# Routed outputs of three groups through memory and indirect DMAs instead of one-hot matmuls

### What does this kernel compute?

```python
def routed(x, w_qr, w_kvr, w_q, w_kv, w_out, null_kv, null_token):      # _L0_ffn_ref
    NQ, NK, H, DH = (256, 128, 8, 64)
    b, n, d = x.shape                        # 8, 512, 256; g = 4 groups
    q_logits = jnp.einsum('bnd,gd->bgn', x, w_qr)
    q_top, q_idx = jax.lax.top_k(q_logits, NQ)
    q_scores = jax.nn.sigmoid(q_top)[..., None]
    queries = x[bidx, q_idx]
    kv_logits = jnp.einsum('bnd,gd->bgn', x, w_kvr)
    kv_top, kv_idx = jax.lax.top_k(kv_logits, NK)
    kv_scores = jax.nn.sigmoid(kv_top)[:, :, None, :, None]
    key_values = x[bidx, kv_idx]
    q = jnp.einsum('bgnd,ged->bgne', queries, w_q)
    k, v = jnp.split(jnp.einsum('bgnd,ged->bgne', key_values, w_kv), 2, axis=-1)
    ...
    v = v * kv_scores                        # a null key and value are put in front
    attn = jax.nn.softmax(jnp.einsum('bghid,bghjd->bghij', q, k) * DH ** (-0.5), axis=-1)
    o = jnp.einsum('bghij,bghjd->bghid', attn, v)
    ...
    o = jnp.einsum('bgne,gde->bgnd', o, w_out) * q_scores
    summed = jnp.zeros_like(x).at[b2, flat_idx].add(flat_o)
    counts = jnp.zeros((b, n), x.dtype).at[b2, flat_idx].add(1.0)[..., None]
    meaned = summed / jnp.clip(counts, 1e-05)
    return jnp.where(counts > 0, meaned, null_token)

x = x + attention(conditioned(x))            # dense part, not touched
return x + routed(rotated(x), ...)
```

### What does the change do?

Outputs of groups 0 to 2 are copied unscaled to `o_rows` and stored to `out_rows_g` in memory, with a row of zeros at 256. GpSimd fetches for every token the row at min(place, 256) by four indirect DMAs, and DVE adds it to x1 times `share` (gate times picked, over the count). Only group 3 and the null outputs still go through PSUM. The sums and ranks of comparisons 5 to 7 each stand one place later in group 0, and the weights of groups 2 and 3 are loaded behind the table's store.

```diff
@@ sync
-            for g in range(1, G):
-                sp.dma_start(w_raw[g][:, :], dr["ws"][g]).then_inc(s[f"raw{g}"], 16)
+            sp.wait_ge(s["rows"], 1)
+            for g in range(G - 1):
+                sp.dma_start(out_rows[g][NQ:NQ + 1, :], gate_t[0:1, 0:2, :, :].rearrange("p t g a -> p (t g a)"))\
+                    .then_inc(s["out_rows"], 16)
+            for g in range(1, G):
+                if g == 2:
+                    sp.wait_ge(s["by_token"], 16)
+                sp.wait_ge(s["raw"], 32 + 16 * g)
+                sp.dma_start(w_raw[g][:, :], dr["ws"][g]).then_inc(s["raw"], 16)
+            for g in range(G - 1):
+                sp.wait_ge(s["out_rows"], 16 * (G - 1 + g))
+                sp.wait_ge(s["oq_hi"], 2 * g + 2)
+                sp.dma_start(out_rows[g][0:NQ, :].rearrange("(c p) d -> p c d", p=P), o_rows[:, :, :])\
+                    .then_inc(s["out_rows"], 16)
@@ gpsimd
+            def return_rows(n):
+                pool.wait_ge(s["place_at"], 1)
+                pool.wait_ge(s["out_rows"], 16 * (G + n))
+                need(pool, "added", NT * n)
+                for k in range(NT):
+                    pool.indirect_dma_start(
+                        back[:, k, :], None, out_rows[n],
+                        bass.IndirectOffsetOnAxis(ap=place_at[:, n, k:k + 1], axis=0)).then_inc(s["returned"], 16)
...
                     if n == 0:
                         one_hot(pool, 3)
-                    output_weights(n + 2)
+                        output_weights(2)
+                if n:
+                    return_rows(n - 1)
+                if n == 2:
+                    output_weights(3)
@@ scalar
             def outputs(n, c):
-                need(act, "sum_ps", n)
+                if n:
+                    act.wait_ge(s["out_rows"], 16 * (G - 1 + n))
                 act.wait_ge(s["out_ps"], n * 2 + c + 1)
+                if n < G - 1:
+                    act.activation(o_rows[:, c, :], bank(5 - c)[:, 0:D], ACT.Copy).then_inc(s["oq_hi"], 1)
...
                 exps(n, 0)
+                if n:
+                    outputs(n - 1, 0)
+                    outputs(n - 1, 1)
                 if not more:
                     exps(n, 1)
-                    outputs(n - 1, 0)
                     exps(n, 2)
@@ tensor
                 if not more:
-                    output(n - 1, [0])
+                    output(n - 1)
                     null_outputs()
                     scores(n, 2)
                     scores(n, 3)
-                    output(n - 1, [1])
                     to_keys(n, 0, 0)
                     to_keys(n, 0, 1)
-                    scatter(n - 1, [0])
...
                     weigh(n)
-                    scatter(n - 1, [1])
                     break
...
                 scores(n, 2)
+                for d in range(ND):
+                    turn_rows(n + 1, d)
+                scores(n, 3)
                 if n == 0:
                     earlier_sums(5)
                     logit_row(6)
-                else:
-                    scatter(n - 1)
-                for d in range(ND):
-                    turn_rows(n + 1, d)
-                scores(n, 3)
                 query_proj(n + 1)
-                if n == 0:
-                    earlier_sums(6)
-                    logit_row(7)
...
                 if n == 0:
-                    earlier_sums(7)
+                    earlier_sums(6)
+                    logit_row(7)
...
                 value_proj(n + 1)
-                place_row(n)
                 weigh(n)
+                if n == 0:
+                    earlier_sums(7)
@@ vector
+            def add_rows(n):
+                dve.wait_ge(s["returned"], NT * 16 * (n + 1))
+                need(dve, "added", NT * n)
+                for k in range(NT):
+                    dve.scalar_tensor_tensor(x1[:, k, :], back[:, k, :], share[:, k, n:n + 1], x1[:, k, :],
+                                             ALU.mult, ALU.add).then_inc(s["added"], 1)
...
-                if n == 0:
-                    rank(5)
-                    compare(6)
                 if more:
                     maxima(n, 3)
                     if n == 0:
-                        rank(6)
+                        rank(5)
                         one_hot(dve, 2)
+                        compare(6)
                     reciprocals(n, 1)
                 else:
                     last_probabilities(0)
                     last_probabilities(1)
-                    low_outputs(n - 1, 1)
+                    add_rows(1)
                 if more:
                     turned(n, 0)
                 if n == 0:
                     indices(2)
-                    compare(7)
-                    rank(7)
+                    rank(6)
                 turned(n, 1)
                 if more:
                     values(n + 1)
-                    one_hot_back(n)
+                if n == 0:
+                    compare(7)
                 low_heads(n)
+                if n == 2:
+                    add_rows(0)
+                if n == 0:
+                    rank(7)
                 if not more:
                     one_hot_back(n)
             low_outputs(G - 1, 0)
             low_outputs(G - 1, 1)
+            add_rows(2)
             finish()
```

More of the change, by code:

```diff
@@ L274, in _ @@
                 sp.dma_start(t["raw_first"][:, c * ND * E:(c + 1) * ND * E], dr["ws"][0][:, c * ND * E:(c + 1) * ND * E])\
-                    .then_inc(t[f"raw0{c}"], 16)
+                    .then_inc(t["raw"], 16)
             sp.dma_start(t["wall"][:, :, :], dr["wc"].rearrange("g p n -> p g n")).then_inc(t["wall_loaded"], 16)
@@ L1305, in phase_routed @@
         cnt = sb("cnt", [P, 4, NT])
+        o_rows = sb("o_rows", [P, 2, D])
+        share = sb("share", [P, NT, G])
+        place_at = sb("place_at", [P, G - 1, NT], U32)
         def const(name):
@@ L1319, in phase_routed @@
         by_token = nc.dram_tensor("by_token", (L, RW), F32).ap()
+        out_rows = [nc.dram_tensor(f"out_rows_{g}", (NQ + 1, D), F32).ap() for g in range(G - 1)]
+        back = hot[:, :, :].rearrange("p t n -> p (t n)")[:, 0:NT * D].bitcast(F32).rearrange("p (t d) -> p t d", t=NT)
         def gate(n, c):
@@ L1336, in phase_routed @@
         s = {n: ctx.enter_context(nc.semaphore("c_" + n)) for n in (
-            "raw1", "raw2", "raw3", "x2_ps", "x2_hi", "x2_lo",
+            "x2_ps", "x2_hi", "x2_lo",
             "gates_act", "gates_dve", "row_ps", "compared", "link", "sums_ps", "place",
@@ L1342, in phase_routed @@
             "pT_ps", "pT_ready", "gateT_ps", "gateT_ready", "o_ps", "oT_ready", "oT_lo", "wo_parts", "out_ps", "oq_hi", "oq_lo",
-            "hot_t", "sum_ps", "fin")}
-        for name in ("stored", "raw00", "raw01", "raw02", "wall_loaded"):
+            "out_rows", "place_at", "returned", "added", "hot_t", "sum_ps", "fin")}
+        for name in ("stored", "raw", "wall_loaded"):
             s[name] = t[name]
@@ L1467, in outputs @@
             def outputs(n, c):
-                need(act, "sum_ps", n)
+                if n:
+                    act.wait_ge(s["out_rows"], 16 * (G - 1 + n))
                 act.wait_ge(s["out_ps"], n * 2 + c + 1)
-                act.activation(oq_hi[:, c, :], bank(5 - c)[:, 0:D], ACT.Copy,
-                               scale=gate(n, c)).then_inc(s["oq_hi"], 1)
+                if n < G - 1:
+                    act.activation(o_rows[:, c, :], bank(5 - c)[:, 0:D], ACT.Copy).then_inc(s["oq_hi"], 1)
+                else:
+                    act.activation(oq_hi[:, c, :], bank(5 - c)[:, 0:D], ACT.Copy,
+                                   scale=gate(n, c)).then_inc(s["oq_hi"], 1)
             act.activation(sig[:, :, :], logits[:, :, :], ACT.Tanh, scale=0.5).then_inc(s["gates_act"], 1)
@@ L1510, in _ @@
                 else:
-                    outputs(n - 1, 1)
                     need(act, "o_ps", n * 2)
@@ L1549, in earlier_sums @@
                 need(pe, "place", m - 1 if m < EARLY_RANKS else m)
-                if m in (4, 7):
-                    pe.wait_ge(s["index_ready"], (m - 1) // 3)
+                if m in (4, 6):
+                    pe.wait_ge(s["index_ready"], m // 2 - 1)
                 pe.matmul(bank(RANK_BANKS[m])[:, 0:NT], from_end[:, :], tile_ends[:, :], start=True, stop=False,
@@ L1596, in indices @@
                 pe.wait_ge(s["hot"], 8 * (n + 1))
-                pe.wait_ge(s["place"], (4, 7, 8)[n - 1])
+                pe.wait_ge(s["place"], (4, 6, 8)[n - 1])
                 for c in range(3):
@@ L1610, in turn_rows @@
                     pe.wait_ge(s["v_ready"], n)
-                need(pe, "oq_lo", (n - 2) * 2 + d + 1)
+                need(pe, "oq_hi", (n - 2) * 2 + d + 1)
                 for c in range(3):
@@ L1618, in query_proj @@
                 pe.wait_ge(s["xg_ready"], n * 2 + 2)
-                pe.wait_ge(s[f"raw{n}" if n else "raw00"], 16)
+                pe.wait_ge(s["raw"], 48 + 16 * n)
                 for c in range(2):
```

(47 more changed lines are left out.)

4 lines of the change are left out of this document (removed).

### Where does the old version spend its time?

The page is one execution under the profiler, slowest core; times in us unless marked ns, Lnnn a source line. Parts: engine busy times, 40 slices in busy tenths (PEclk is TensorE's granted clock), DMA queues, the critical chain, the costliest instruction groups (busy, mean ns, idle before and its releaser), DMA issues. The chain is left out here.

```text
span 302.6 us, 4928 instructions; the slowest of 8 cores (294.3 to 302.6 us)
## 1 busy us (share of the span) xinstructions
PE 281.1 (93%) x1812; PEld 212.3 (70%) x1812; DVE 182.0 (60%) x459; ACT 143.2 (47%) x381; POOL 96.4 (32%) x72
## 2 busy tenths in 40 slices
PE   8599959999899999999899999999896999999994
PEld 6346736545454868888797887768676688887784
DVE  4647976777746556544469711587737643746573
ACT  2367665786785142222475722112460264572741
POOL 5426639500000033000026500750517945522200
PEclk9689996999999999999999999799998999999998
DMA  7981230000000093000000000498201000100002
GB/s 154 327 236 50 100 141 0 2 2 1 3 0 0 1 344 145 2 0 0 3 0 0 2 2 0 155 334 347 57 0 44 15 2 18 38 0 0 2 0 72
DMA packets 5431, 19.66 MB, mean 65 GB/s; under 512 B 624, under 2 KB 2416, under 8 KB 4512
## 3 DMA queue, kind: packets, MB, share of 16 engines
q1 hardware_dynamic: 4400, 14.44, 14.4%
q0 software_dynamic: 1008, 4.90, 4.7%
HBM read 18.25 MB, written 1.06 MB: 64 GB/s over the span
## 5 line engine op out<-in xcount | busy, mean ns | idle before, releaser
L966 DVE TENSOR_REDUCE mtok<-ps 128x1 f32<-128x512 f32 x64 | 40.8, 686 | 12.9 <-PE ps L575 12.3
L387 ACT ACTIVATE p_t<-ps 128x512 f32<-128x512 f32 x64 | 34.3, 602 | 15.5 <-PE ps L601 15.4
L601 PE MATMUL ps<-stack_q,stack_k 128*128 128x512 f32 x64 | 26.1, 451 | 3.2 <-DMA stack_q<-mrow 3.0
L575 PE MATMUL ps<-stack_k,stack_q 128*128 128x512 f32 x64 | 25.6, 434 | 0.6 <-DVE mtok L966 0.3
L1462 ACT ACTIVATE p<-ps,fneg 128x129 f32<-128x129 f32 x64 | 22.6, 377 | 6.4 <-DVE fneg L1914 6.4
L1419 POOL TENSOR_TENSOR p<-p,frec 128x1024 f32<-128x1024 f32 x7 | 13.3, 1897 | 36.4 <-DVE frec L1922 36.4
L601 PEld LDWEIGHTS ps<-stack_q,stack_k 128*128 128x128 f32 x64 | 12.5, 202 | 15.3 <-ACT p_t L387 9.9
L1857 DVE SCALAR_TENSOR_TENSOR not_after<-ps,logits,mask_b 128x512 bf16<-128x512 f32 (+3 forms) x32 | 15.5, 546 | 4.9 <-PE ps L1542 4.9
L615 PE MATMUL ps<-p_t,va 128*32 128x512 f32 x128 | 17.0, 604 | 0.4 <-ACT p_t L387 0.3
L1575 PE MATMUL ps<-xg,raw 128*128 128x256 f32 (+1 forms) x96 | 17.1, 331 | 0.0
L575 PEld LDWEIGHTS ps<-stack_k,stack_q 128*128 128x128 f32 x64 | 12.8, 202 | 4.9 <-ACT stack_k L363 1.7
(11 more groups left out here) (298 smaller groups left out, 753.3 us busy)
## 6 DMA issues: line engine op xcount, KB each, us to landing
raw<-in_ws SPq DMA_DIRECT2D x3, 1536.0 KB, 16.1
mlp_raw<-in_wm POOLq DMA_DIRECT2D x3, 1024.0 KB, 5.4
wall<-in_wc SPq DMA_DIRECT2D x1, 2064.0 KB, 12.5
raw_first<-in_ws SPq DMA_DIRECT2D x3, 512.0 KB, 5.8
wa<-in_wa SPq DMA_DIRECT2D x2, 512.0 KB, 7.9
null_v<-in_nv SPq DMA_DIRECT2D x1, 1024.0 KB, 7.2
wb_raw<-in_wb SPq DMA_DIRECT2D x1, 896.0 KB, 11.9
by_token<-p POOLq DMA_DIRECT2D x1, 528.0 KB, 8.8
```

What stands on the lines that cost most here:

```text
L387: act.activation(p_t[:, step % 2, j, :], bank(later_bank(u)), ACT.Exp, scale=0.25)\
L575: pe.matmul(bank(u % 3), stack_q[:, h, c * P:(c + 1) * P], stack_k[:, h // 2, :], start=True, stop=True).then_inc(s["s_ps"], 1)
L601: pe.matmul(bank(later_bank(u)), stack_k[:, h // 2, kt * P:(kt + 1) * P], stack_q[:, h, :], start=True, stop=True).then_inc(s["st_ps"], 1)
L966: dve.tensor_reduce(mtok[:, c, column:column + 1], bank(u % 3), AX, ALU.max).then_inc(s["smax"], 1)
```

### How fast was the old version?

| | us |
|---|---|
| median of 3 runs (lowest 302.97) | 303.67 |
| the profiled execution, its time | 304.51 |
| its slowest core's span | 302.6 |
| spans of the 8 cores | 294.3 to 302.6 |
| PE, DVE, ACT, POOL busy | 281.1, 182.0, 143.2, 96.4 |

### What was expected?

TensorE was taken to bound the kernel from 200 us on. Gains of 7.7 + 3.5 us less losses of 3 + 0.8 + 2.1 + 2.3 us left 3 us net: 300.6 us, range 296.0 to 304.0.

### What happened to the run time?

New time over old: 1.0355, so slower.

The changed kernel takes 315.52 us (median of 4 runs, 311.23 to 316.91) against 303.32 us for the kernel before beside it: a ratio of 1.0355, 95% interval 1.0231 to 1.048. The profiled execution took 315.51 us, with spans of 303.1 to 313.4 us. It was forecast at 300.6 us.

A forecast was written before the change was run, and what follows sets the result against it.

The forecast's parts named there:

- The indirect returns fit into GpSimd's idle time: GpSimd: four issues of indirect returns per group, about 1 us each, were to fit into its idle time.
- The prediction's way to the slower side: GpSimd: return issues, 5 us a group with waits, precede needed probabilities; two groups lose 3 us each, ending at 306 us.
- the late rank: Group 0's last rank ends about 4.5 us behind the value projection, delaying GpSimd's one-hots; TensorE's group 3 index sums stand about 3 us.
- 3.5 us of waits saved in group 0: TensorE, group 0: some 3.5 us to go from waits for gathered rows, the table's one-hots and the last comparison.
- Two of its waits: TensorE, group 0: waits of 0.8 us for the table's one-hots and 1.7 us for the last comparison, among those to shrink.
- the wait for the gathered rows: TensorE, group 0: a 1.6 us wait, to shrink as gathers could start about 2.5 us earlier with weights behind the table store.
- 7.7 us for three scatters and three place rows: TensorE: scatters of groups 0 to 2, about 2.1 us each, and three place rows, 0.44 us each, removed at full length.
- 2.54 - 0.8 = 1.7 us for group 2: Group 2: ScalarE evicts both output tiles before its second exponentials, so about 0.8 us of the scatter's 2.1 us becomes a wait.
- Group 3's own loss: Group 3: output no longer fills the probabilities wait, and DVE has added adds; 2.5 to 3 us counted, 2.3 in the sum.
- the scatter of group 2 count for nothing: TensorE: 2.1 us not gained from removing group 2's scatter, entered as a loss in the sum.

### Why was the prediction wrong?

It forecast 300.6 us, 3 us faster; the kernel became 12.2 us slower (315.52 against 303.32 us, a ratio of 1.0355). By groups, in the mean of the cores, its terms make group 0 shorter by 3.9 us, group 1 longer by 0.5, group 2 shorter by 1.7 and group 3 longer by 2.3 us. Measured were 0.2 us shorter, and 1.7, 0.6 and 8.5 us longer. So 6.2 us of the miss lie in group 3, 3.7 in group 0, 2.3 in group 2 and 1.3 in group 1.

**The main cause, which the sum had nothing for: a fetch in GpSimd's queue that waits for a late add on DVE.** GpSimd fetches the returned rows of group 1 into the tile that held those of group 0, so the fetch waits for DVE's adds of group 0, which stand at the end of group 2 in DVE's queue. Behind this fetch stand the output weights of group 3 and then its probabilities, on which TensorE depends. GpSimd stood for 8.6 us on six cores and 10.4 us on two; the four fetches and the weights then took 8.2 us, 3.5 of them the weights, which the kernel before had done by 261.5 us, long ahead of this place. TensorE stood for 5.6 to 6.0 us on every core, and behind that its granted clock fell to 0.57 over ten us on a core that had 1.00 in the kernel before. The part from the first scores of group 3 to the end went from 23.5 to 32.0 us in the mean of the cores. With those adds alone moved ahead of the last reciprocals of group 2, the wait was 2.4 us, this part 27.5 us and the kernel 310.55 us (1.0138): the queue is 4.5 of this part's 8.5 us. A like delay put alone into the kernel before (TensorE standing 7.3 instead of 0.7 us) made it 311.14 us and this part 31.9 us. No run parts the share of the fetches from that of the moved weights.

**"The indirect returns fit into GpSimd's idle time" failed.** The prediction held the length of the issues, about 5 us a group, against the idle time. That size was right: four issues took 4.8 us. So was the idle time: at this place GpSimd had stood for 11.2 us in the kernel before. But the fetch could not start in it, as the adds that it waits for came at its end. This wait stands in the diff, in front of the fetches. The prediction's way to the slower side named the right place, probabilities behind the returns' issues, but with 3 us in each of two groups; it was 6 us in one, and its 306 us were too few because it priced neither the other terms nor the clock.

**Waits were priced at their length.** In the kernel before with the delay alone, 6.6 us more of waiting cost 8.4 us. Behind the late rank, a wait of 2.8 us cost 4.1 to 4.2 us on six cores. Behind these waits, where TensorE had stood, 2 us stretches show a grant of 0.50. By the Trainium skill, "TensorE: Matmul & The Clock Gate", What's actually happening, the array runs at 1.2 instead of 2.4 GHz after idling until it has been busy again. The trace agrees behind these waits; why two cores of the changed kernel's profile had 0.81 while TensorE was busy throughout stays open.

**The late rank: right step, too small a price, and the gain that was to pay for it stayed out.** The last rank of group 0 was put behind a comparison, and a stall of 3 us at the index sums of group 3 was forecast for it. The stall came, with 2.7 to 2.8 us, but with the clock behind it it cost 4.1 to 4.2 us. It was to be paid for by 3.5 us of waits saved in group 0; group 0 became only 0.2 us shorter in the mean. Two of its waits did shrink (0.8 us gone, 1.7 to 0.7 us). But the wait for the gathered rows, forecast to go, grew on most cores: 1.1 to 4.2 us on all eight, where it had been 1.3 to 1.6 us on four and nothing on the other four. The prediction read it from the slowest core, which was one of the four that had it. The gathers were to start 2.5 us earlier. They started 7.1 us after the table's store on every core, where it had been 9.1 us on the slowest and 7.1 to 10.5 us over the eight, and then ran while the weights behind the table loaded: from the last of the three issues to TensorE's use of the rows it took 4.8 to 7.8 us on the eight cores, against 4.2 us on the slowest core before. That this comes from the weights is likely and not shown by the time: with the adds moved, the rank order put back and the weights of group 2 no longer held behind the table, it took 5.5 us at most instead of 8.8 us and the longest wait was 2.0 instead of 4.3 us, but the time did not change measurably. With the rank order alone put back, group 1 took 18.0 instead of 22.4 us on average, group 0 25.5 instead of 24.7 us, and the kernel 313.3 us.

**What was taken from TensorE is worth its length where nothing else takes its place.** The forecast counted 7.7 us for three scatters and three place rows. With the rank order back, groups 1 and 2 took 18.0 and 18.1 us, on the cores that the fetches did not disturb, against 20.7 and 19.7 us, 4.3 us together. The forecast had 2.54 us for group 1 and 2.54 - 0.8 = 1.7 us for group 2; measured are 2.7 and 1.6. The remaining 0.44 us in group 0 is too small to be seen there.

**Group 3's own loss was sized a little short.** The forecast let the scatter of group 2 count for nothing there, as its work had filled a wait, and took 2.3 us more for the eight adds on DVE and that wait, although it had counted 2.5 to 3 us for them. With the adds moved, the rank order back and no fetches, where no queue and no fetch stood in the way, group 3 took 26.1 to 26.2 us, 2.7 us more than before.

**The fetches disturb the other engines: not in the sum.** While seven indirect DMAs were in flight, the semaphore updates of TensorE's scores came 1.7 to 5.3 us late on the cores of one die. DVE, which waits for them, stood for up to 3.1 us, TensorE then ran dry and its clock fell; with the adds moved and the rank order back, group 2 took 20.9 to 24.3 us there, against 18.1 us on the other die. Without the fetches it took 18.1 us on every core, and the kernel 305.0 instead of 308.2 us.

So three causes are shown, each by a run of its own, but not equally well in time. Moving the adds took the ratio to the kernel before from 1.0355 (1.0231 to 1.048) to 1.0138 (1.0049 to 1.0228), 5.0 us in the medians. The rank order on top of it took it to 1.0091 (1.0033 to 1.015) and leaving out the fetches to 1.0047 (0.9999 to 1.0095). These intervals overlap; what shows these two causes is the length of group 1 (22.5 to 18.0 us) and of group 2 (20.9 to 24.3 us down to 18.1 us on four cores), and for the fetches also the mean of the eight cores' spans (300.2 to 297.35 us). Without all three the changed kernel is level with the kernel before: what is won on the scatters goes to the 2.7 us of group 3 and to a group 0 that was no shorter.

### What carries over to other kernels?

Before work is moved to an engine with idle time, ask when in that idle time it can start. Read the wait at the head of the work as well as its length: all that stands behind it in that queue waits too, and a tile used for two groups ties the second fetch to the last reader of the first. (A second tile would untie them; no run here tried it.) Price a wait of TensorE at more than its length, as the matmuls behind it can run at the lower clock: here 6.6 us of waiting cost 8.4 us, and 2.8 us cost 4.1 to 4.2 us. Where an instruction removed from the bounding engine had been filling another's latency, count what it filled: here group 3 lost 2.7 us by losing the scatter of group 2 and the split of that group's output, and by the adds that came in. And read a wait that is to be saved on all cores: the one for the gathered rows was there on four of eight.

### What did the runs show of the hardware?

While seven indirect DMAs in a row (three gathers and four fetches of 128 rows each) were in flight, what TensorE signals came late, on one die only. With the adds moved and the rank order back, on a core of the disturbed die (core 3), they kept the core's DMA engines 0.87 to 0.90 busy over their last 4 us, at 88 to 96 GB/s. There the semaphore updates of TensorE's scores came 4.9 and 4.6 us after the matmuls' ends, where the other die has them 0.02 to 0.03 us after, and DVE stood for 3.1 us until 0.03 us after the first. On a core of the same kernel's other die (core 4), with the same queue on GpSimd, the same DMAs kept the engines 0.36 to 0.51 busy at 80 to 135 GB/s (252 to 260 us), and no update was late:

```profile
256.00:258.00 2.00, 2.00 (x21) 1.88 (x18) 1.72 (x3) 0.85 (x5) 1.40 (x2) 1.00 0.48 113
```

GpSimd's last issue on core 3 had ended at 257.55 us and DVE stood until 259.56, so for the last 2 us no issue can have held it up. The Trainium skill, "SBUF — State Buffer", Who interferes with whom, has DVE and GpSimd share one pair of ports as the only such tie between engines; for those 2 us this tie cannot be the cause, as no instruction of GpSimd is recorded in them. The Trainium skill, "Runtime: NRT & Kernel Launch", Instruction fetch mechanics, has each sequencer fetch its instructions through its own DMA queue. That DVE stood for such a fetch does not fit the trace: it started 0.03 us after the semaphore that it waits for, and from 250 to 262 us all 336 DMA packets of this core are those of the indirect DMAs. Smaller delays, of up to 1.7 us, stand in group 0 on some cores of every kernel profiled here, the one before too. What holds TensorE's updates up stays open, as does why one die has it and the other not.
